# Causal heads without the wait for the last stores, and the feed-forward norm moved within local attention's drain

**Trace summary.** How to read it: one execution, slowest core, us unless ns; L and a number is a source line. 1 busy time by engine, 2 the same in 40 slices (tenths; PEclk the granted TensorE clock), 3 DMA queues, 4 the chain that set the end, 5 groups by cost and what they waited for, 6 DMA issues and landing times. The chain is left out here.

```text
span 2542.8 us, 61218 instructions
## 1 busy us (share of the span) xinstructions
PE 2355.8 (93%) x21440; PEld 1513.3 (60%) x21440; DVE 2077.4 (82%) x6003; ACT 1735.4 (68%) x4218; POOL 1397.1 (55%) x1516
## 2 busy tenths in 40 slices
PE   5599999999898999999999976999999999699997
PEld 2277777777565777777775643555555554455553
DVE  7688888888566888888886878888888885499997
ACT  6777877877445877877875675466666667366665
POOL 6777777776224777777763542233333334256655
PEclk8799999999899999999999988799999999799999
DMA  4011111111001111111110026122222220000000
GB/s 129 23 31 36 33 34 36 32 35 40 11 17 44 35 32 36 36 31 36 34 37 14 17 73 183 49 69 73 70 70 73 67 72 21 1 14 13 13 13 17
DMA packets 81189, 108.14 MB, mean 43 GB/s; under 512 B 31962, under 2 KB 57462, under 8 KB 76150
## 3 DMA queue, kind: packets, MB, share of 16 engines
q1 hardware_dynamic: 79846, 103.70, 15.6%
q10 hardware_dynamic: 1040, 0.52, 0.1%
HBM read 48.27 MB, written 16.78 MB: 26 GB/s over the span
## 5 line engine op out<-in xcount | busy, mean ns | idle before, releaser
L1522 DVE TENSOR_REDUCE maxima<-scores_a 128x1 f32<-128x512 f32 (+3 forms) x1024 | 429.9, 481 | 77.3 <-PE scores_a L1420 77.2
L1402 POOL TENSOR_SCALAR_AFFINE_SELECT probs_t<-probs_t 128x384 f32<-128x384 f32 (+1 forms) x512 | 196.5, 408 | 372.7 <-ACT probs_t L1504 372.7
L623 POOL TENSOR_TENSOR rnorm<-sumsq,mhalf 128x16 f32<-128x16 f32 x128 | 372.7, 2912 | 45.8 <-DVE sumsq L868 44.6
L1502 ACT ACTIVATE probs_t<-scores_b 128x1024 f32<-128x1024 f32 x256 | 262.2, 1024 | 169.1 <-PE scores_b L1468 169.1
L619 POOL TENSOR_TENSOR rot_a<-rot_a,rot_b 128x512 f32<-128x512 f32 x128 | 163.5, 1278 | 239.8 <-DVE rot_b L858 239.8
L1418 PE MATMUL scores_a<-k_stack,q_stack 72*128 72x512 bf16 (+3 forms) x1024 | 243.6, 314 | 9.3 <-PEq L1134 8.6
L615 POOL TENSOR_TENSOR rot_a<-rot_a,rot_b 128x512 f32<-128x512 f32 x128 | 216.3, 1690 | 0.0
L776 ACT ACTIVATE o_t<-o_ps 128x512 f32<-128x512 f32 x128 | 76.4, 597 | 189.6 <-PE o_ps L690 189.6
L1420 PE MATMUL scores_a<-mk 128*128 128x128 bf16 x1024 | 196.8, 227 | 0.0
L1468 PE MATMUL scores_b<-q_stack,k_stack 75*128 75x512 bf16 (+3 forms) x1024 | 186.4, 305 | 4.7 <-ACT probs_t L1502 4.4
L1433 PE MATMUL o_t_quad<-probs_t,values_quad 128*32 128x512 f32 (+3 forms) x2048 | 178.1, 443 | 2.6 <-POOL probs_t L1402 2.6
(11 more groups left out here) (214 smaller groups left out, 6660.8 us busy)
## 6 DMA issues: line engine op xcount, KB each, us to landing
vx<-v SPq DMA_DIRECT2D x256, 130.0 KB, 2.3
q_stack<-qk_split SPq DMA_DIRECT2D x96, 192.0 KB
k_stack<-qk_split SPq DMA_DIRECT2D x96, 192.0 KB
qk_split<-qk_parts SPq DMA_DIRECT2D x16, 768.0 KB, 4.1
out_dram<-out SPq DMA_DIRECT2D x16, 256.0 KB, 2.3
s_shifted<-S SPq DMA_DIRECT2D x32, 127.0 KB
wq<-in_L_ffn_wqkv SPq DMA_DIRECT2D x2, 768.0 KB, 5.5
q_stack<-neg_max_parts SPq DMA_DIRECT2D x96, 8.0 KB, 1.8
```

What stands on the lines that cost most here:

```text
L623: pool.tensor_tensor(rn[:, :], ss[:, :], mhalf[:, :], ALU.pow).then_inc(q["rn"].sem, 1)
L1402: pool.affine_select(diag, diag, [[0, n_], [1, P]], ALU.is_ge, 0.0, base=0, channel_multiplier=-1).then_inc(cut.sem, 1)
L1502: act.activation(PT[u][c][:, 0:1024], B[:, 0:1024], ACT.Exp).then_inc(ex.sem, 1)
L1522: last = dve.tensor_reduce(MX[g][:, hh % GH, i:i + 1], A[:, OFF[i]:OFF[i] + (i + 1) * P], AX, ALU.max)
```

**Starting point.**

| what | value |
|---|---|
| median of 3 runs | 2541.47 us (2536.43 to 2542.23) |
| the profiled execution: its time, its span | 2544.48 us, 2542.8 us |
| mean granted TensorE clock | 0.961 |
| TensorE matmul busy | 2355.8 us (93%) |
| VectorE busy | 2077.4 us (82%) |
| ScalarE busy | 1735.4 us (68%) |
| GpSimd busy | 1397.1 us (55%) |

**Computes.**

```python
x = x + LN(conv(LN(x), filt))                 # 16 batches of 512 x 128, causal filter of 256 taps
x = x + LN(ffn(LN(x)))                        # "ffn" is a model of two layers, s = LN(x) its stream:
#   h = shift_token(s); q, k, v = split(h @ wqkv); q, k = rotary(l2norm(q)*qs, l2norm(k)*ks)
#   s = s + softmax(8 q k^T, windows of 64 and the one before, causal) v @ wo      (8 heads of 64)
#   h = shift_token(s); h = LN(h)*lg + lb;  a, g = split(h @ w1 + b1);  s = s + (a*gelu(g)) @ w2 + b2
x = x + LN(attn(LN(x)))                       # causal attention, 16 heads of 8:
#   q, k, v = split(x @ w_attn + b); softmax(causal(q k^T / sqrt(8))) v @ w_proj + b_proj
x = x + LN(moe(LN(x)))                        # top 2 of 16 experts and 2 shared ones
```

**Modification.** The statistics of the feed-forward norm move on VectorE from the end of slot NT to slot NT+1, behind the maximum of the last tile's scores. ScalarE's half of the normed rows moves from the end of slot NT+1 to the end of slot NT+2. The stage ahead of the causal heads no longer waits for its stores to land; each batch's loads of the stacks wait for that batch's store instead. The tile of the split parts now lives on through the heads, and the heads' output tile takes the place of a tile that is no longer used.

```diff
--- before.py
+++ after.py
@@ -806,7 +806,7 @@
                         after(act, q["ssq"], i - 1, 2)
                         after(act, q["qkps"], i, 2)
                         act.activation(SQ[:, Q_], QK[:, Q_], ACT.Square).then_inc(q["sq"].sem, 1)
-                    if n == NT + 1:
+                    if n == NT + 2:
                         qf["ln"].apply_act(act, L * NB, lambda t: [HB[:, t, HALF:D]], lambda t: [SHB[0][:, t, :]])\
                           .then_inc(qf["hb"].sem, 1)
 
@@ -828,6 +828,9 @@
                         after(dve, q["ex"], i - 1, 2)
                         after(dve, q["sc"], i)
                         dve.tensor_reduce(mx[:, :], SCH, AX, ALU.max, negate=True).then_inc(q["nmx"].sem, 1)
+                    if n == NT + 1:
+                        dve.wait_ge(qf["shd"][0].sem, L * NB * 16 + 32)
+                        qf["ln"].stats(dve, L * NB, lambda t: [S[:, t, 0:HALF], SHB[0][:, t, :]])
                     if has(n, 1):
                         i, b, t = tile(n - 1)
                         after(dve, q["radd"], i, 1)
@@ -878,9 +881,6 @@
                         after(dve, q["ot"], i - 1)
                         dve.tensor_tensor(ON[:, :, :].rearrange("p (b h) d -> p b h d", b=2), OH[:, :, :, 0:DH],
                                           rech.unsqueeze(3).to_broadcast([P, 2, 4, DH]), ALU.mult).then_inc(q["d3"].sem, 1)
-                    if n == NT:
-                        dve.wait_ge(qf["shd"][0].sem, L * NB * 16 + 32)
-                        qf["ln"].stats(dve, L * NB, lambda t: [S[:, t, 0:HALF], SHB[0][:, t, :]])
                     if n == NT + 1:
                         qf["ln"].shift(dve, L * NB)
                         qf["ln"].apply(dve, L * NB, lambda t: [HB[:, t, 0:HALF]], lambda t: [S[:, t, 0:HALF]])\
@@ -1079,6 +1079,8 @@
         KS = [sb(f"k_stack{u}", [P, H2, SEQ], BF16, ctx=outer) for u in range(2)]
         GH = 8
         loaded = [[steps(f"cat_loaded{u}{g}") for g in range(2)] for u in range(2)]
+        PARTS = [sb(f"qk_parts{u}", [P, 2, 3, SEQ], BF16, ctx=outer) for u in range(2)]
+        stored = [steps(f"cin_stored{u}") for u in range(2)]
         ONES = sb("stack_ones", [3, SEQ], BF16, ctx=outer)
         ones_ok, set_ok = steps("cat_ones"), steps("cat_stacks_set", 2)
         MAXR = 3 * 3 * D2
@@ -1108,7 +1110,6 @@
             Y = sb("attn_in", [P, TB, D], ctx=ctx)
             YT = sb("attn_in_t", [P, SEQ], ctx=ctx)
             Rm = [sb(f"qk_rest{k}", [P, SEQ], ctx=ctx) for k in range(2)]
-            PARTS = [sb(f"qk_parts{u}", [P, 2, 3, SEQ], BF16, ctx=ctx) for u in range(2)]
             st = sb("cin_pieces", [P, TB, 6], ctx=ctx)
             mv = [sb(f"cin_mv{u}", [P, TB, 2], ctx=ctx) for u in range(2)]
             ve = [sb(f"cin_var{u}", [P, TB], ctx=ctx) for u in range(2)]
@@ -1123,7 +1124,6 @@
                 steps("cin_" + n) for n in ("y_ok", "tp", "yt", "vps", "vst", "bs"))
             qk, p1, rest, p3 = (steps("cin_" + n, 2) for n in ("qk", "part1", "rest", "part3"))
             p2 = [steps(f"cin_part2_{n}") for n in "qk"]
-            stored = [steps(f"cin_stored{u}") for u in range(2)]
 
             def items(s):
 
@@ -1149,8 +1149,6 @@
                             g, a = divmod((n - 2) // 2, 3)
                             load_stacks(sp, 0, 0, g, (a,))
                     sp.wait_ge(set_ok.sem, 32)
-                    for u in range(2):
-                        sp.wait_ge(stored[u].sem, 16 * (NB // 2))
 
                 @block.gpsimd
                 def _(pool):
@@ -1313,7 +1311,7 @@
             MP = [sb(f"neg_max_parts{g}", [GH * TB, 3, P], BF16, ctx=ctx) for g in range(2)]
             PT = [[sb(f"probs_t{u}_{c}", [P, 1280], ctx=ctx) for c in range(QH)] for u in range(2)]
             VS = [sb(f"values_quad{u}", [P, TB, QH, CW], ctx=ctx) for u in range(2)]
-            OS = sb("o_quad", [P, SEQ], ctx=ctx)
+            OS = first.T[0][:, :, :].rearrange("p t d -> p (t d)")
             rec = sb("crec", [P, TB, QH], ctx=ctx)
             A = ps("scores_a", [P, 3 * 512], ctx)
             B = ps("scores_b", [P, 3 * 512], ctx)
@@ -1364,7 +1362,9 @@
                     def load(b, ub, g):
 
                         sp.wait_ge(sc2.sem, sc2.at((b - 2) * H2 + (g + 1) * GH - 1))
+                        sp.wait_ge(stored[ub].sem, 16 * (b // 2 + 1))
                         load_stacks(sp, b, ub, g)
+                    sp.wait_ge(stored[1].sem, 16)
                     for g in range(2):
                         load_stacks(sp, 1, 1, g)
                     maxima(0, 0, 0)
```

**Forecast.** The prediction took three seams where engines wait for each other, none at full load, as the bound. Gains of 3.5 + 2.2 + 2.5 = 8.2 us gave 2533.3 us, between 2528.5 and 2538.5 us.

**After the run.** The changed kernel took 2522.01 us (median of 6 runs, 2520.21 to 2527.89), the kernel before 2540.14 us in the same comparison.

The account below looks back on a forecast made before the run.

Parts of the forecast that it names:

- The order of the drain: Local attention's two drains: exponentials no longer wait behind the norm, nor the maximum behind the statistics; 2.2 and 2.5 us gained.
- The wait for the stores: Start of the causal heads: the first head begins once the last store is issued, a gain of 3.5 us.
- the price of the clock: TensorE in local attention's drains: the lower clock may give some tenths back, or never fall and win another microsecond.
- The way to a slower kernel: Lower clock through both drains into the feed-forward stages, costing more than the 8 us won: about 2545 us; slower, chance 0.03.

**Why the prediction was wrong in its size.**

**The main cause.** More than half of the gain, about 10 of 18 us, is TensorE's clock in local attention's drains and in the feed-forward stage behind the first one. In the kernel before the granted clock was 0.71 and 0.75 of full speed over the two drains and 0.58 in the 10 us behind the first; with the change it was 1.00 in all of them, in both of its traces. The clock and the order of the work come apart in the kernel before with nothing but idle-time matmuls added to its drains, 0.20% faster (0.09 to 0.31%): with the clock at 1.00 its first drain took 17.32 us instead of 20.72, and the feed-forward stage behind it 134.87 us instead of 138.40, with no wait taken away. So the clock was worth 3.4 and 3.5 us there. The change brings that drain to 15.16 us, so the order is worth the last 2.2 us. The stage behind repeats well: it took 134.87 or 134.88 us in the five traces in which it began at full clock, and 136.87 to 138.40 us in the three in which it did not.

**The order of the drain: right.** The forecast said 2.2 us for the first drain and 2.5 us for the second, from the exponentials that no longer stand behind the norm on ScalarE and the maximum that no longer stands behind the statistics. At full clock the first gave 17.32 - 15.16 = 2.2 us: the first transposes come 0.5 us earlier in it, the output projection another 1.6 us. In the second drain the added matmuls held the clock only to near the end (0.95 on average), so the 18.17 - 15.15 = 3.0 us there still hold a little of the clock.

**The wait for the stores: right.** The forecast said 3.5 us. From the end of the last store's issue to the first load it was 3.8 us before and 0.5 us after, so 3.3 us went; with only this part of the change the kernel took 2537.4 us, 0.12% less (0.26% to nothing), which by itself does not set the gain apart from nothing. The stage as a whole is shorter by more: 89.2 to 90.7 us in the three traces without the wait, 93.9 to 95.4 us in the five with it, 4.7 us between the means. In those three a store also landed after 3.6 us (median) instead of 3.9 to 4.1 us; why was not tried.

**The step that failed: the price of the clock.** The forecast set the clock beside the sum as a matter of "some tenths" to give back or one microsecond to win. The row was there, eight matmuls of the output projection at 1.91 us after 1.16 us, but it was priced as a feature of two instructions and not of a stretch. Read over the drain it is 148 matmuls at 0.71; read one stage further it is TensorE at 0.58 in a feed-forward stage where it was busy for 8.91 of 10 us. That is 3.4 + 3.5 us for the first drain and the stage behind it, and in the second drain some 2.7 us (20.33 - 15.15 less the 2.5 us that were forecast for the order): an estimate of about 10 us beside the sum of 8.2 us. Together they make 18 us, within the 14 to 19 us that the runs show.

**The way to a slower kernel did not come.** It supposed a lower clock through the drains after the change. That lower clock was what the kernel before had.

**Which move did it.** In a drain the probabilities of the last tile are computed and transposed in two halves; in the kernel before, the exponentials of the second half stand behind the norm on ScalarE. With ScalarE's half of the norm moved and nothing else, the kernel took 2528.9 us (0.38% less, 0.25 to 0.52%, so 6 to 13 us) and both traced drains ran at 1.00; they took 15.70 and 16.05 us against 17.32 and 18.17 us with the added matmuls, so at most 3.7 us of the gain are the order's. With the statistics moved and nothing else it took 2538.3 us (0.14% less, 0.03 to 0.25%), at 0.72 and 0.93. Over all traces, the eight drains in which the second exponentials do not stand behind the norm ran at 1.00, but for one at 0.96; the six in which they do, with nothing added, ran at 0.71 to 0.93.

**What stays open.** Why the clock falls where it does, and why the new order mostly keeps it up. No pause of TensorE in any of these drains was longer than 1.9 us, and the pause ahead of the last tile's first transposes does not decide it: after 1.4 us they took 0.98 us in the first drain of before, after 1.7 us 0.66 us in the second, and after 1.4 us 0.66 us with ScalarE's move alone, where the clock stayed up to the end. Nor can that move have decided this case: in the first drain of before the clock was down at 639 to 640 us, ahead of the norm that is moved (643.10 us), and up to there TensorE's work and pauses are the same in both kernels. The same code has also gone either way later: with both moves of the norm and the stores as before, one drain ran at 0.96, the clock falling near its end, and the feed-forward stage behind it took 137.07 instead of 134.93 us. So the clock held in most of the drains in the new order, seven of eight; no run shows that this order must hold it. The Trainium skill, in "TensorE: Matmul & The Clock Gate", section "A second HAM failure mode: psum-queue depth-cycling", tells of another kernel in which short pauses between groups of matmuls make the clock swing between its two levels; the first drain of before agrees with that in so far as its clock fell at 639 us, was back at 1.00 by 650 us and was at 0.50 again from 653 us, with no pause above 1.5 us.

**What to carry to other kernels.**

In the drain of a software pipeline each engine works its list in order, so work for the next stage that waits for another engine belongs behind the last links of the chain: one norm of 1.43 us ahead of the exponentials cost 1.6 us of a drain in order, and moving it away made the kernel 6 to 13 us faster in all. When a matmul in a thin stretch takes longer than the same one a slot earlier, read the granted clock of the whole stretch and of the stage behind it before pricing the change, since a stage that TensorE bounds pays for a clock that fell before it began: the second feed-forward stage took some 134.9 us where it began at 1.00 and 136.8 to 138.1 us where it did not, in four traces each. To tell a clock from an order, keep the order and fill TensorE's idle time with matmuls that nobody reads.

**What the runs showed of the hardware.**

- The same matmuls after the same pause of 1.4 us ran at either level: 0.98 us with the clock falling in the first drain of before, 0.66 us with only ScalarE's half of the norm moved, which changes nothing on TensorE up to there.
- The lower clock outlasted the pauses that preceded it: with the statistics moved alone, TensorE came out of the second drain at the lower level and got through 16 matmul instructions in the next 10 us, busy for 8.91 us, where it got through 44 at full clock.
- The length of a slow stretch is a matter of the execution: the heads began at 0.50 in every trace and left it after about 45 us, once after 60 us, which moved the kernel by 6.5 us with no change in its instructions.
